# Token scales spread by a product of turned pieces, gate products released by the Silu, and a down-projection with the tokens held still

**Profile.** How to read it: one execution, slowest core, us unless ns; L and a number is a source line. 1 busy time by engine, 2 the same in 40 slices (tenths; PEclk the granted TensorE clock), 3 DMA queues, 4 the chain that set the end, 5 groups by cost and what they waited for, 6 DMA issues and landing times. The chain is left out here.

```text
span 932.8 us, 22078 instructions
## 1 busy us (share of the span) xinstructions
PE 852.5 (91%) x9081; PEld 643.3 (69%) x9106; DVE 689.4 (74%) x885; ACT 494.9 (53%) x697; POOL 423.6 (45%) x279
## 2 busy tenths in 40 slices
PE   4889999999999977876999999999999998899997
PEld 3656666666666635654777778778787876778785
DVE  6576786967869895796788878888788764465556
ACT  4534353443535425754877668776687564364351
POOL 1361331213312362567577776777767556241100
PEclk9989999999999998987999999999999999999999
DMA  9413333342334335100000000000000000786571
GB/s 301 137 53 117 92 114 115 96 131 91 117 111 128 104 116 205 33 14 13 2 13 14 13 13 2 14 14 13 13 2 14 13 14 2 172 179 156 149 182 67
DMA packets 59787, 73.46 MB, mean 79 GB/s; under 512 B 20720, under 2 KB 45296, under 8 KB 59120
## 3 DMA queue, kind: packets, MB, share of 16 engines
q1 hardware_dynamic: 59696, 72.15, 27.8%
HBM read 46.57 MB, written 21.36 MB: 73 GB/s over the span
## 5 line engine op out<-in xcount | busy, mean ns | idle before, releaser
L389 PE MATMUL bank<-norm_hi,ff_hi 128*128 128x512 f32 x256 | 111.3, 435 | 13.3 <-DVE f_h L1442 11.8
L879 ACT ACTIVATE g<-bank 128x512 f32<-128x512 f32 x64 | 38.3, 599 | 152.3 <-PE bank L391 152.3
L391 PE MATMUL bank<-norm_hi,ff_lo 128*128 128x512 f32 x256 | 101.9, 398 | 0.0
L390 PE MATMUL bank<-norm_lo,ff_hi 128*128 128x512 f32 x256 | 101.8, 398 | 0.0
L1218 DVE TENSOR_TENSOR h<-bank,g 128x512 f32<-128x512 f32 x64 | 44.2, 691 | 75.3 <-PE bank L391 75.0
L764 POOL TENSOR_TENSOR pT_lo<-pr,pT_hi 128x1024 bf16<-128x1024 f32 x32 | 80.6, 2522 | 25.8 <-ACT pT_hi L988 25.8
L391 PE MATMUL bank<-norm_hi,k_lo 128*128 128x512 f32 (+1 forms) x256 | 87.0, 340 | 0.0
L1442 DVE TENSOR_TENSOR f_h<-bank,f_g 128x512 f32<-128x512 f32 x64 | 43.9, 685 | 49.4 <-PE bank L391 41.0
L1447 DVE TENSOR_TENSOR f_lo<-f_h,f_hi 128x512 fp32r<-128x512 f32 x64 | 70.8, 1106 | 8.3 <-ACT f_hi L1012 8.3
L389 PEld LDWEIGHTS bank<-norm_hi,ff_hi 128*128 128x128 f32 x256 | 49.1, 192 | 32.7 <-DVE f_h L1442 17.2
L389 PE MATMUL bank<-norm_hi,k_hi 128*128 128x512 f32 x128 | 62.1, 485 | 4.8 <-DVE up_lo L401 2.4
(11 more groups left out here) (230 smaller groups left out, 2537.7 us busy)
## 6 DMA issues: line engine op xcount, KB each, us to landing
raw_a<-in_genW SPq DMA_DIRECT2D x64, 256.0 KB
generated<-raw_b SPq DMA_DIRECT2D x32, 512.0 KB, 3.0
wd<-generated SPq DMA_DIRECT2D x16, 512.0 KB, 5.3
wu<-generated SPq DMA_DIRECT2D x16, 512.0 KB, 7.0
x<-in_xT SPq DMA_DIRECT2D x8, 512.0 KB, 13.1
vB<-vT SPq DMA_DIRECT2D x64, 64.0 KB
out_T<-o SPq DMA_DIRECT2D x16, 256.0 KB, 6.7
raw_a<-in_upT SPq DMA_DIRECT2D x4, 512.0 KB, 7.5
```

The costliest lines, as they stand in the source:

```text
L389: nc.tensor.matmul(out_, w_hi, hi, start=start, stop=False)
L390: nc.tensor.matmul(out_, w_hi, lo, start=False, stop=False)
L391: return nc.tensor.matmul(out_, w_lo, hi, start=False, stop=stop)
L879: nc.scalar.activation(g[:, m % 2], bank[2 * (m % 2)][:], ACT.Gelu).then_inc(g_ready, 1)
```

**Timings so far.**

| what | value |
| --- | --- |
| median time of 3 runs | 931.35 us (930.33 to 934.18) |
| the profiled execution | 934.3 us, span 932.8 us |
| PE busy | 852.5 us (91%), 9,081 instructions |
| PEld (weight loads) busy | 643.3 us (69%) |
| DVE busy | 689.4 us (74%), 885 instructions |
| ACT busy | 494.9 us (53%), 697 instructions |
| POOL busy | 423.6 us (45%), 279 instructions |
| mean granted TensorE clock | 0.98 |

**Computes.**

```python
# layer 0: conditioned RMS norm, GELU-gated feed-forward, quantized down-projection
h = x * ((cond @ norm_w.T + 1)[:, None, :] * rsqrt(mean(x * x) + 1e-6))
val, gate = split(h @ up_w.T)                      # 2 x 1024
h = val * gelu(gate)
x = x + act_quant(h) @ weight_quant(down_w).T      # act_quant: per token 127 / max|h|, round, times max|h| / 127
# layer 1: adaptive RMS norm, attention with 16 heads, then SwiGLU with its own norm
x = x + a_alpha * attention(ada_rmsnorm(x, cond), W_q, W_k, W_v, W_o)
n = ada_rmsnorm(x, cond)
x = x + f_alpha * ((silu(n @ gate_w.T) * (n @ hidden_w.T)) @ out_w.T + out_b)
# layer 2: per-sequence generated adapter, 256 -> 128 -> 256
Wd_b = Wd + 0.1 * (cond @ Wdd.T + bdd);  Wu_b = Wu + 0.1 * (cond @ Wdu.T + bdu)
x = x + relu(x @ Wd_b.T + bd) @ Wu_b.T + bu
# layer 3: layer norm with a shift from cond
out = (layernorm(x) * weight + bias + tanh(cond @ lin_w.T + lin_b)) * weight + bias
```

**Modification.** Three parts of the program are changed.

1. Token scales of layer 0, chunks 0 to 6. VectorE splits the two scales of each token into two fp32r pieces each and writes them to every 32nd column of a small tile; TensorE turns that tile with one transpose (`turn_pieces`), VectorE copies it four times behind a mask (`place_rows`), and TensorE spreads each scale with one fp32r product (`row_of` by `spread_rows`). The constants for it are set by GpSimd during the setup, between two sums of squares. The last chunk keeps its diagonals.
2. In `gate_value`, the gate products of a tile wait for the Silu of the tile before (`f_act`) in place of its multiplication; only the value products wait for the multiplication (`f_mult`). In the one step that follows the last attention unit, VectorE's second `normalize` and ScalarE's `o_part` go behind a feed-forward operation.
3. `down_last` holds 64 tokens in the array and moves the 128 columns of a sequence's weights, two sequences side by side in the array, 16 matmuls as before. The result has tokens on the partitions, so ScalarE copies it out (`take_rows`), four transposes turn it (`turn_down`), and the ReLU follows from their output. `down_last` of chunk 0 now also waits for the last reading of a mean of squares from bank 2.

```diff
@@ -123,6 +123,7 @@
...
                 set_pool = sem("set_pool")
+                rows_set = sem("rows_set")
                 set_dve = sem("set_dve")
@@ -163,6 +164,20 @@
...
                         norm0.pool_sum(pool, 0, True)
+                        nc.gpsimd.memset(pieces[:], 0.0).then_inc(rows_set, 1)
+                        nc.gpsimd.memset(row_of_f[:], 0.0).then_inc(rows_set, 1)
+                        nc.gpsimd.memset(row_block[:], 1.0).then_inc(rows_set, 1)
+                        for n, first in enumerate(32 * g + part for g in range(4) for part in range(2)):
+                            pool.wait_ge(rows_set, 3 + n)
+                            nc.gpsimd.affine_select(out=row_of_f[:], in_=row_of_f[:], compare_op=ALU.not_equal, fill=1.0, base=-first,
+                                                    pattern=[[-2, 2], [0, P]], channel_multiplier=1).then_inc(rows_set, 1)
+                        pool.wait_ge(rows_set, 11)
+                        nc.gpsimd.tensor_copy(row_of[:], row_of_f[:]).then_inc(rows_set, 1)
+                        nc.gpsimd.affine_select(out=row_block[:], in_=row_block[:], compare_op=ALU.is_ge, fill=0.0, base=0,
+                                                pattern=[[-32, 4]], channel_multiplier=1).then_inc(rows_set, 1)
+                        pool.wait_ge(rows_set, 13)
+                        nc.gpsimd.affine_select(out=row_block[:], in_=row_block[:], compare_op=ALU.is_ge, fill=0.0, base=31,
+                                                pattern=[[32, 4]], channel_multiplier=-1).then_inc(rows_set, 1)
                         norm0.pool_sum(pool, 1)
@@ -471,6 +486,11 @@
...
+        spread_rows = place("spread_rows", [P, 4, P], F32R, DIAG_AT)
+        pieces = place("pieces", [P, 4, 32], F32, DIAG_AT + 2048)
+        row_of = place("row_of", [P, 2, P], F32R, DIAG_AT + 2560)
+        row_block = place("row_block", [P, 4], F32, DIAG_AT + 3584)
+        row_of_f = place("row_of_f", [P, 2, P], F32, RS_AT)
         wd = place("wd", [P, 2, HALVES, CB, BN], F32, H_AT)
@@ -510,6 +530,7 @@
...
                 diag_ready = sem("l0_diag")
+                piece_ready, piece_turned, rows_spread = sem("l0_piece"), sem("l0_piece_turned"), sem("l0_rows_spread")
                 r_psum = sem("l0_r_psum")
@@ -606,6 +627,8 @@
...
                 narrow = place("narrow", [P, T], F32, G_AT)
+                rows = over(k0_hi, "rows", [P, T], F32)
+                rows_ready, narrow_ready = sem("b_rows"), sem("b_narrow")
                 xb_ready, down_ready, relu_ready, ident_ready, up_ready = sem("b_xb"), sem("b_down"), sem("b_relu"), sem("b_ident"), sem("b_up")
@@ -1102,10 +1125,17 @@
...
-                            act.wait_ge(down_ready, c + 1)
+                            act.wait_ge(narrow_ready, c + 1)
                             if c > 0:
...
                             nc.scalar.activation(narrow[:], bank[3][:], ACT.Relu, bias=vec[:, BD, 0:1]).then_inc(relu_ready, 1)
+
+                        def take_rows(c):
+
+                            act.wait_ge(down_ready, c + 1)
+                            if c > 0:
+                                act.wait_ge(narrow_ready, c)
+                            nc.scalar.activation(rows[:], r0[:], ACT.Copy).then_inc(rows_ready, 1)
@@ -1129,10 +1159,12 @@
...
                             if last:
-                                relu(last[0])
+                                take_rows(last[0])
                             if ff:
...
                                 silu(c, m)
+                            if last:
+                                relu(last[0])
                             if j is not None:
@@ -1149,13 +1181,17 @@
...
                                 widen(last[1])
-                                relu(last[1])
+                                take_rows(last[1])
                             if ahead:
                                 q_part(u + 1)
-                            if before:
+                            if before and ahead:
                                 o_part(u - 1)
...
                                 silu(c, m + 2)
+                            if last:
+                                relu(last[1])
+                            if before and not ahead:
+                                o_part(u - 1)
                             if ahead:
@@ -1179,12 +1215,14 @@
...
                             if last and len(last) > 2:
+                                take_rows(last[2])
                                 relu(last[2])
...
                             widen(CHUNKS - 1)
+                            take_rows(CHUNKS - 1)
                             relu(CHUNKS - 1)
@@ -1268,11 +1306,28 @@
...
                             if not (isinstance(c, int) and c == 0):
-                                dve.wait_ge(diag_ready, c * 8)
+                                dve.wait_ge(piece_ready, c * 4)
                                 dve.wait_ge(r_psum, c * 2)
...
                             nc.vector.reciprocal(tok[:, 2], tok[:, 1]).then_inc(tok_ready, 1)
+
+                        def scale_pieces(c):
+
+                            dve.wait_ge(tok_ready, c * 3 + 3)
+                            for j in range(2):
+                                by = wscale[:, 3:4] if j else 127.0
+                                high = pieces[:, :, 2 * j].bitcast(F32R)
+                                nc.vector.tensor_scalar(high, tok[:, 2 - j], by, None, ALU.mult).then_inc(piece_ready, 1)
+                                dve.wait_ge(piece_ready, c * 4 + 2 * j + 1)
+                                nc.vector.scalar_tensor_tensor(out=pieces[:, :, 2 * j + 1].bitcast(F32R), in0=tok[:, 2 - j], scalar=by,
+                                                               in1=pieces[:, :, 2 * j], op0=ALU.mult, op1=ALU.subtract).then_inc(piece_ready, 1)
+
+                        def place_rows(c):
+
+                            dve.wait_ge(piece_turned, c + 1)
+                            nc.vector.tensor_tensor(spread_rows[:], over_second(bank[4][:, 0:P], 4),
+                                                    row_block[:].unsqueeze(2).broadcast_to([P, 4, P]), ALU.mult).then_inc(rows_spread, 1)
@@ -1349,8 +1404,9 @@
...
                                     token_scales(c - 1, bank[4])
-                                    diagonal(c - 1, 1)
-                                    diagonal(c - 1, 0)
+                                    scale_pieces(c - 1)
+                                if m == 2 and "p" in what:
+                                    place_rows(c - 1)
                                 if m == 2 and "n" in what:
@@ -1581,10 +1637,12 @@
...
                                 statistics(last[0])
-                            if before:
+                            if before and u < UNITS:
                                 normalize(u - 1, 1)
...
                                 gated_ff(c, m + 1)
+                            if u == UNITS:
+                                normalize(u - 1, 1)
                             if ahead:
@@ -1708,14 +1766,19 @@
...
-                            pe.wait_ge(diag_ready, c * 8)
+                            pe.wait_ge(rows_spread, c)
                             if again:
...
                             for j in range(2):
-                                nc.tensor.matmul(bank[6 + j], ones[:], diag[:, j].rearrange("p i t -> p (i t)"),
+                                nc.tensor.matmul(bank[6 + j], row_of[:, j], spread_rows[:].rearrange("p i t -> p (i t)"),
                                                  start=True, stop=True).then_inc(r_psum, 1)
+
+                        def turn_pieces(c):
+
+                            pe.wait_ge(piece_ready, c * 4)
+                            nc.tensor.transpose(bank[4][:, 0:P], pieces[:].rearrange("p i n -> p (i n)"), ident[:]).then_inc(piece_turned, 1)
@@ -1741,6 +1804,8 @@
...
                                     nc.tensor.matmul(bank[5][:, 0:1], mean1[:], wscale[:, 0:1], start=True, stop=True).then_inc(wmean, 1)
+                                if m == 2 and "p" in what:
+                                    turn_pieces(c)
                                 if m == 3 and "p" in what:
@@ -1924,10 +1989,12 @@
...
                             if n > 0:
-                                pe.wait_ge(f_mult, n)
+                                pe.wait_ge(f_act, n)
                             if m % 4 == 0 and n > 0:
...
                             for off, done, to in ((0, f_gate, bank[0]), (FF, f_val, bank[1])):
+                                if off and n > 0:
+                                    pe.wait_ge(f_mult, n)
                                 at = slice(off + m * P, off + (m + 1) * P)
@@ -1976,12 +2043,24 @@
...
                                 pe.wait_ge(relu_ready, c)
-                            for b in range(CB):
-                                tokens = span(c * CB + b, L)
+                            if c == 0:
```

(25 more changed lines are left out.)

**Effect.** The edit saved 2.4% of the run time.

The changed kernel takes 910.55 us (median of 4 runs, 908.63 to 911.95), against 932.76 us for the kernel before on the same chip: a ratio of 0.976, 95% interval 0.973 to 0.980. The profiled execution has a span of 907.1 us where it had 932.8; those 25.7 us are 3.5 more than the 22.2 between the medians, for the profiled execution after is the fastest of its four (908.63) and the one before (934.3) lies above the median.

The account below looks back on a forecast made before the run. TensorE was taken to bound all three changed places; gains of 7.9, 8.5 and 7.6 us sum to 24.0 us, to 907.4 us. With some returning as waits, the forecast was 910 us, range 902 to 919.

Parts of the forecast that it names:

- The token scales: Layer 0, seven chunks: each gives up 1.72 us, takes on 0.48 us and a 0.11 us transpose; 7.9 us gained.
- The gates: Gate products: six of 0.24 us fill 1.4 us of each wait for f_h (11.8 us waited); 8.5 us gained.
- The down-projection: Seven passes on the chain: 3.52 to 1.88 us each, plus 0.44 us of transposes; 7.6 us gained in all.
- the new wait for the reading of bank 2: Down-projection, chunk 0: must wait for the mean at 811 us to be read out; about 0.8 us lost once.
- The allowance: Whole kernel: some of the 24.0 us returns as waits, so 910 us is forecast in place of 907.4.
- the wait named for it: Whole kernel: some gain returns as waits for the ReLU behind its transposes or for VectorE.
- The other side: Slower case: 16 weight loads don't overlap, pieces stall layer 0, VectorE eats the gates' gain; 938 us, slower chance 0.03.

**Why the prediction came out right, and which terms were off.**

The forecast was 910 us: a sum of 24.0 us of gains, less 2.6 us held back. The kernel takes 910.55, and the medians lie 22.2 us apart. TensorE was the bound in all three places, as the prediction said, and each part gave back TensorE time on the path that sets the end. The main cause of the measured outcome is this: the change removes passes and waits from an engine that was 91% busy (852.5 us busy before, 832.4 after), worth 8.0 us in layer 0, 10.0 us in the stretch with the gates (1.6 of them a lower clock in the trace of the kernel before) and 5.8 us in the last four steps.

**The token scales, 7.9 us forecast: right in mechanism and size.** The claim was that two fp32 products a chunk (1.71 us) become two fp32r products (0.48 us) and one transpose (0.11 us). With the old spread put back alone, layer 0 grew by 8.0 us. With only the number format of the product put back, and VectorE keeping its lighter work, it grew by 8.9. Those two differ by the clock early in the layer. From chunk 2 on, which holds six of the seven spreads at a clock of 1.00, the kernel before took 236.3 us, the changed one 229.3, the one with the old spread 236.3 and the one with only the number format put back 236.4. So the whole gain is TensorE's passes: 7.0 us in six chunks. The diagonal blocks that left VectorE are worth nothing, because VectorE had slack in this stage (203.57 us busy of 270) and because what replaced them is nearly as long (VectorE is only 3.0 us less busy over those six chunks).

Two terms of this sum were off and nearly cancel. The transposes were priced at 0.11 us a chunk, and six of them cost 0.1 us together; why they are nearly free was not looked into. A chunk in the middle of the layer so got 1.25 us shorter, not 1.13 (38.86 and 39.01 us before, 37.60 and 37.75 after). Against that, the last chunk gained only 0.75 us: TensorE waits there once more for ScalarE's `raw_b`, so that these waits come to 5.2 us in five in place of 4.8 us in four. For the pieces themselves the trace of the kernel after lists no wait of TensorE, as the prediction said.

Layer 0 gained 8.7 us in the two traces, 0.7 more than this part explains. Just behind the first long wait of TensorE the clock differs: the granted clock there, in two windows of 4 us (start:end, length, busy us of PE, PEld, DVE, ACT, POOL, then the clock), was in the kernel before

```profile
64.00:68.00 4.00, 4.00 (x10) 2.40 (x9) 3.93 (x16) 0.00 (x0) 0.00 (x0) 0.50 0.00 0
68.00:72.00 4.00, 4.00 (x15) 2.62 (x15) 1.63 (x3) 1.09 (x2) 0.00 (x0) 0.90 0.72 215
```

and in the kernel after

```profile
64.00:68.00 4.00, 4.00 (x12) 2.53 (x13) 3.50 (x13) 0.00 (x0) 0.07 (x1) 0.62 0.00 0
68.00:72.00 4.00, 4.00 (x18) 2.82 (x17) 2.04 (x3) 1.09 (x2) 0.00 (x0) 1.00 0.83 232
```

By an estimate from these clocks, that is 0.9 us of matmuls. The kernel with the old spread put back shows 0.63 and 1.00 there, so this difference isn't the spread's.

**The gates, 8.5 us forecast: right in size, but what was left over is something else.** The prediction took 11.8 us of waits for the multiplication, and left a third of it to VectorE being late. In the stretch from the first Silu to the last mean none of those waits is left. In their place stand 3.3 us of waits for the Silu, and 2.0 us in ten short waits for VectorE's `kB`, which neither the kernel before nor the one with the gate wait undone has. So VectorE being late with the multiplication was the wrong reason for the remainder. Over all its causes TensorE's idle time in this stretch fell by 6.3 us (15.5 to 9.2), and its busy time by 3.6 us (352.1 to 348.4); together these are the 10.0 us. Of the busy time, 1.6 us is a lower clock in the kernel before: for 3.5 us, behind a stretch in which TensorE was busy for 1.12 of 3.30 us, it shows

```profile
775.30:778.80 3.50, 3.50 (x10) 2.71 (x9) 1.36 (x2) 0.89 (x2) 2.58 (x2) 0.51 0.00 0
```

and no other kernel of the study shows a clock below 1.00 between its first Silu and its last mean. Whether the longer idle time before the change brings it, or the moment, stays open with one trace of each: with the order undone TensorE stood as long at once in the same step, 2.2 us, and kept a clock of 1.00. Without it the gain of this stretch is 8.4 us, next to the 8.5 forecast.

What the prediction did not price is the new order of the last attention steps. With the order undone alone, the stretch took 358.4 us against 357.6; with the early gates undone alone, 364.0; with neither, 367.6. Taking the 1.6 us off the last, early gates alone bring 7.5 us, the order alone 2.0, both 8.4. In part they cure the same wait: TensorE stood 1.8 us for a multiplication that VectorE did behind two reciprocals. With the multiplication moved ahead alone 0.8 us of that wait is left, with early gate products alone 0.4, and with both none. In the steady units the gain is 0.36 us each (29.07 to 28.71 us between the Silus of two units), in the last two attention steps 2.5 (with the 1.6 of the clock) and 2.9 us.

**The down-projection, 7.6 us forecast: mechanism right, size 1.8 us too large.** A pass (the 16 products of one chunk) went from 3.52 to 1.90 us (1.88 forecast), the transposes cost 0.44 us and the new wait for the reading of bank 2 0.9 us. With the old pass put back alone, the last four steps grew from 99.0 to 104.8 us, so the part is worth 5.8. Small additions behind each new pass had been left out of the sum. Read from the two chains, the first gate matmul behind a pass takes 0.43 us where it took 0.28 (1.0 us over seven; behind the up-projection, which already used both sides, it took 0.43 in the kernel before too, so this could have been read beforehand), the up-projection 1.95 where it took 1.88 (0.4 us over six), and once the turning back of the chunk before took 1.35 us instead of 0.87, stretched by waits for VectorE's normalized tiles. That makes 1.9 us, where the measured passes, transposes and wait leave 1.5 us to explain, so 0.4 us the other way is unaccounted for.

The pass is short because the two sides of the array work at the same time. With the same products and the same narrow weight loads, but one side first, it took 3.26 us: 102 ns a record instead of 59. So the swap without the taking of turns (64 columns held and 128 moved instead of 128 held and 64 moved) brings only 0.26 us of the 1.62. The Trainium skill gives just this recipe in "TensorEngine Tiling (Array Packing)", section "When to Use Tiling": with 64 moving columns, swap the stationary and the moving side and use two column tiles. The traces agree: 3.52 to 1.90 us.

What set the old pass is not shown. Its records started every 110 ns. The Trainium skill's page "TensorE: Matmul & The Clock Gate", section "LDWEIGHTS (loading the stationary operand)", puts a weight load at the number of columns over 1.2 in ns; by that, an estimate for the 32 loads of 128 columns of the old pass is 3.4 us, and the measured 3.52 would fit a pass that its weight loads had set. The trace's own record of such a load lasts 192 ns, longer than the page's 107, so the records overlap and don't settle it. No run here changed the width of a weight load by itself.

**The allowance.** The prediction took 2.6 us off its sum for waits that would come back. By the medians 1.8 us came back (24.0 less 22.2), which is the size that the down-projection lacks. But it wasn't the wait named for it: in the last four steps of the changed kernel the trace lists no wait of TensorE for the ReLU. The stretch between layer 0 and the first Silu differs by 1.2 us, where the other kernels of the study scatter between 106.5 and 109.3 us with no change in it, so one trace is good to a microsecond or two. The hit within a microsecond is partly luck.

**The other side.** The way to a slower kernel was that the small weight loads wouldn't overlap and the pieces would stall layer 0. The first was tried in effect: with the sides one after the other, the last four steps took 108.1 us, 3.3 more than before the change. Without the side-by-side work this part would have been a loss; the other two would still have carried the kernel (0.988 of before).

**What to carry to other kernels.**

On an engine that is busy for over 90% of a stage, price a change in that engine's own passes, from rows of the same shape in the same trace: that gave 7.9 against 8.0 us and 1.88 against 1.90. Then add the engine's small costs behind each new block (here 0.15 us at the first matmul behind a pass), and count two cures of one wait once: the new order cost 0.8 us to undo with the early gates in place, and was worth 2.0 us without them. Before a difference of two traces is given to an edit, compare the granted clock step by step: here 1.6 of 10.0 us, and a difference of 0.9 us that looked like the price of seven transposes, came with the clock. For short moving operands, hold them in the array instead, and let neighbouring products take turns between the two sides; the order of the loop alone made 1.90 or 3.26 us.

**What the hardware showed that was not expected.**

- The tail took 16.8 or 16.9 us in five of the eight kernels and about 18.5 in three (gate wait undone, order undone, old down-projection), though its instructions are the same in two of these and the changed kernel. In the 4 us before the last statistics the granted clock was 0.63 in the kernel with the gate wait undone, 0.64 with the order undone and 0.62 with the old down-projection, and 1.00 in the changed one: a mixture of the two levels of 1.2 and 2.4 GHz. TensorE had waited just before in all of them, 1.9 us in the changed kernel too (for ScalarE's copy of the rows and VectorE's normalized tile), so that alone doesn't tell them apart. With one profile of each, whether the kernels or the moment decide it stays open. It is worth 1.7 us, more than some effects asked for here.
- The same happens behind TensorE's first long wait, near 60 us (the clock of 64 to 68 us was 0.50 in the kernel before and 0.62 in the changed one), and in the kernel before once more at 775 us (0.51 for 3.5 us).
